# Half blocks, one mask for four column tiles, and a new order of loads in a first attention

## What was changed

- Max units and score units are cut in half blocks of 64 rows, two column tiles of TensorE. One unit is now one PSUM bank of four tiles of 128 columns; the mask is added by two matmuls of 512 columns on the column tiles. A pass has 8 max units in place of 16, and one runs with each score unit. VectorE no longer masks any of them.
- The values are summed from half blocks too, the two halves in different PSUM banks. ScalarE copies the one half out and VectorE adds the other to it (`add_half`).
- The first stack's keys are loaded in nine loads, three after each part's store.
- The weight products, and VectorE's copies of them, come after the first pass's maxima; the first score unit waits for them.

```diff
@@ -476,14 +477,11 @@
 
             return PASSES[i // NS] + (i % NS,)
 
-        def masked_by_vector(u):
-            return u % 2 == 1
-
         def stack_loads(k):
-            return 16 * (8 + 7 * (k // 4))
-
-        MAX_UNITS = 2 * KT
-        MAX_AHEAD = 3 * KT
+            return 16 * (8 + (6 if k % 4 == 0 else 0) + 7 * (k // 4))
+
+        MAX_UNITS = KT
+        MAX_AHEAD = 3 * KT // 2
 
         @block.sync
@@ -536,9 +534,8 @@
             sp.dma_start(bsb[:], bp).then_inc(s_cst, 16)
             sp.dma_start(vsb[:], vp).then_inc(s_cst, 16)
             sp.dma_start(csb[:, n_first:CN], cp[:, n_first:CN]).then_inc(s_cst, 16)
+            constant_rows(0)
             sp.dma_start(wsb[:, w_first:WN], wp[:, w_first:WN]).then_inc(s_w, 16)
-            for k in range(3):
-                constant_rows(k)
 
             def rope_load(i):
@@ -558,6 +555,11 @@
                              scr_q[b, i, g].rearrange("d h s -> d (h s)").unsqueeze(1).broadcast_to([D, 3, G * S]))\
                     .then_inc(w_st[k % 4], 16)
 
+            def load_key_part(k, part, i):
+                b, g = PASSES[k]
+                sp.dma_start(stacks[k % 4][1][3 * D * i + part:3 * D * (i + 1):3].rearrange("p h s -> p (h s)"),
+                             scr_k[b, g, :, part].rearrange("d h s -> d (h s)")).then_inc(w_st[k % 4], 16)
+
             def load_keys(k, i):
                 b, g = PASSES[k]
                 sp.dma_start(stacks[k % 4][1][3 * D * i:3 * D * (i + 1)].rearrange("p h s -> p (h s)"),
@@ -590,29 +593,25 @@
 
             def window_attention():
                 store_part(0, 0, 0)
-                store_part(0, 1, 0)
-                store_part(0, 0, 1)
-                sp.wait_ge(s_sq[0], 16)
-                load_queries(0, 0)
-                store_part(0, 1, 1)
-                store_part(0, 0, 2)
-                store_part(0, 1, 2)
-                for i in (1, 2):
+                for i in range(3):
+                    store_part(0, 1, i)
+                    if i < 2:
+                        store_part(0, 0, i + 1)
                     sp.wait_ge(s_sq[i], 16)
                     load_queries(0, i)
-                sp.wait_ge(s_scr[0], 16 * 3)
-                for i in range(3):
-                    load_keys(0, i)
+                    sp.wait_ge(s_sk[i], 16)
+                    for j in range(3):
+                        load_key_part(0, i, j)
                 sp.wait_ge(w_st[0], stack_loads(0))
                 load(1)
                 for i in range(3):
                     for t in range(2):
                         store_part(1, t, i)
-                sp.wait_ge(s_scr[1], 16 * 6)
                 load_max(0)
                 load(2)
                 load(3)
                 load_max(1)
+                sp.wait_ge(s_scr, 16 * 6)
                 for k in range(4, len(PASSES)):
                     load(k)
                     load_max(k - 2)
@@ -826,28 +825,25 @@
 
                 for i in range(3):
                     act.wait_ge(s_sq[i], 16)
-                for b in range(B):
-                    act.wait_ge(s_scr[b], 16 * (6 if b else 3))
+                    act.wait_ge(s_sk[i], 16)
+                act.wait_ge(s_scr, 16 * 6)
 
                 def copy_half(k, half):
                     b, g = PASSES[k]
                     act.wait_ge(q["pv"], 2 * k + 1 + half)
                     nc.scalar.activation(half_out[g // 2][:, b * S + half * CH:b * S + (half + 1) * CH],
-                                         bank(6 + half), ACT.Copy).then_inc(q["oc"], 1)
+                                         bank(6 + half), ACT.Copy).then_inc(w_oc, 1)
 
                 for n in range(KT * len(PASSES)):
                     k, st, hd = n // KT, n % KT // G, n % G
                     act.wait_ge(q["sc"], n + 1)
                     if k and hd == 0:
                         act.wait_ge(q["pv"], 2 * k - 1 + st)
-                    src = ps[:, 2 * (n % 2):2 * (n % 2) + 2, 0:2 * W_A]
-                    dst = prob[:, st, hd].rearrange("p (a s) -> p a s", a=2)[:, :, 0:2 * W_A]
-                    nc.scalar.activation(dst, src, ACT.Exp, scale=SCALE).then_inc(q["ex"], 1)
+                    nc.scalar.activation(prob[:, st, hd], bank(n % 2), ACT.Exp, scale=SCALE).then_inc(q["ex"], 1)
+                    if k % 2 and n % KT == 6:
+                        copy_half(k, 0)
                     if k and k % 2 == 0 and n % KT == 2:
-                        copy_half(k - 1, 0)
                         copy_half(k - 1, 1)
-                    if n == KT * len(PASSES) - 2:
-                        copy_half(k, 0)
                 reciprocal_guess(AW, 0)
                 copy_half(len(PASSES) - 1, 1)
                 reciprocal_guess(AW, 1)
@@ -1166,6 +1162,26 @@
                         nc.vector.tensor_copy(vd[:, 4 * c:4 * c + 4], bank(c).rearrange("p (t e) -> p t e", t=4))\
                             .then_inc(q["vf"], 1)
 
+            def weight_copies():
+                for k in range(2):
+                    dve.wait_ge(s_fa, k + 1)
+                    nc.vector.tensor_copy(nsq[:, k, 0:128], ps[:, k, 0:128]).then_inc(s_fb, 1)
+                dve.wait_ge(s_fa, 3)
+                nc.vector.tensor_copy(fm[:], ps[:, 2, 0:128]).then_inc(s_fb, 1)
+                dve.wait_ge(s_fa, 4)
+                for k in range(2):
+                    nc.vector.tensor_copy(by_head(g_kv[:, k * P:(k + 1) * P]),
+                                          shared_key(ps[:, 3, 32 * k:32 * k + 32]))
+                nc.vector.tensor_copy(g_kv[:, 2 * P:], ps[:, 3, 64:96]).then_inc(s_fb, 1)
+                dve.wait_ge(s_fa, 5)
+                nc.vector.tensor_copy(rb[:], ps[:, 6, 0:2]).then_inc(s_fb, 1)
+                dve.wait_ge(s_fa, 6)
+                for k, name in enumerate(OUT_WEIGHTS):
+                    ins = nc.vector.tensor_copy(w_(name), ps[:, 7, k * P:(k + 1) * P])
+                ins.then_inc(s_fb, 1)
+                dve.wait_ge(s_w, 16)
+                nc.vector.tensor_tensor(w_("sf_w"), w_("sf_w"), w_("sf_m"), ALU.mult).then_inc(s_fb, 1)
+
             def window_maxima():
 
                 def step(k):
@@ -1186,26 +1202,32 @@
                     nc.vector.tensor_tensor(mxp[:, k % 2, 2], mxt[:, k % 2, 1], mxp[:, k % 2, 1], ALU.subtract)\
                         .then_inc(w_n, 1)
 
+                def add_half(k, half):
+                    b, g = PASSES[k]
+                    dve.wait_ge(w_oc, k + half)
+                    lo = 0 if half else HB
+                    cols = half_out[g // 2][:, b * S + half * CH + lo:b * S + (half + 1) * CH]
+                    nc.vector.tensor_tensor(cols, bank(2 + half)[:, lo:CH], cols, ALU.add).then_inc(q["oc"], 1)
+
                 for m in range(MAX_UNITS * len(PASSES)):
                     k, u = m // MAX_UNITS, m % MAX_UNITS
                     dve.wait_ge(w_s, m + 1)
-                    if masked_by_vector(u):
-                        if m >= 4:
-                            dve.wait_ge(w_m, m - 3)
-                        for j in range(2):
-                            ins = nc.vector.tensor_tensor_reduce(
-                                out=masked[:, (m // 2) % 2, j], in0=bank(4 + m % 2)[:, j * W_A:(j + 1) * W_A],
-                                in1=c_("band_q"), scale=1.0, scalar=NEG, op0=ALU.add, op1=ALU.max,
-                                accum_out=mxq[:, k % 2, 2 * u + j:2 * u + j + 1])
-                        ins.then_inc(w_m, 1)
-                    else:
-                        nc.vector.tensor_reduce(mxq[:, k % 2, 2 * u:2 * u + 2],
-                                                bank(4 + m % 2)[:, 0:2 * W_A].rearrange("p (t s) -> p t s", t=2),
-                                                AX.X, ALU.max).then_inc(w_m, 1)
+                    nc.vector.tensor_reduce(mxq[:, k % 2, 4 * u:4 * u + 4],
+                                            bank(4 + m % 2).rearrange("p (t s) -> p t s", t=4),
+                                            AX.X, ALU.max).then_inc(w_m, 1)
                     if u == MAX_UNITS - 1:
                         step(k)
-                    if k == len(PASSES) - 1 and u == KT:
+                        if k == 0:
+                            weight_copies()
+                    n = m - MAX_AHEAD
+                    if n > 0 and n // KT % 2 == 1 and n % KT == 5:
+                        add_half(n // KT, 0)
+                    if n > KT and n // KT % 2 == 0 and n % KT == 1:
+                        add_half(n // KT - 1, 1)
+                    if k == len(PASSES) - 1 and u == KT // 2:
                         first_numerators(AW)
+                for half in range(2):
+                    add_half(len(PASSES) - 1, half)
 
             def group_mask(g):
                 return c_("group")[:, g:g + 1]
@@ -1609,35 +1613,55 @@
                     ins = mm(o[:, tt * r:(tt + 1) * r], z[:, (4 * c + tt) * P:(4 * c + tt + 1) * P], wv)
                 return ins
 
+            def weight_products():
```

(131 more changed lines are left out.)

## What the kernel has to compute

```python
qb, kb, vb = (t.reshape(b, h, s // 64, 64, d) for t in (q, k, v))
k2 = concat([previous block of kb, kb], axis=3)      # 128 keys for 64 queries
v2 = concat([previous block of vb, vb], axis=3)
scores = einsum('bhnqd,bhnkd->bhnqk', qb, k2) / sqrt(d)
delta = qi - kj + 64
valid = (delta >= 0) & (delta <= 64) & (key exists)
p = softmax(where(valid, scores + slope[h] * delta, -inf))
out = einsum('bhnqk,bhnkd->bhnqd', p, v2)
```

## Where the time went without the edit

| | |
|---|---|
| time, median of 3 runs | 1088.47 us (1081.61 to 1089.74) |
| profiled execution: time, span | 1088.91 us, 1085.6 us |
| TensorE busy | 986.0 us (91%) |
| VectorE, ScalarE busy | 568.1 us, 557.1 us |
| weight products on TensorE begin, and end | 32.68 us, 39.45 us |
| first attention's last sum of values begins | 187.74 us |
| windows 120 to 140 us: TensorE, VectorE, ScalarE busy | 18.37, 13.35, 9.93 us |
| the same, granted TensorE clock, DMA share | 1.00, 0.45 |
| windows 46 to 62 us: granted TensorE clock | 0.50 |
| windows 82 to 100 us: granted TensorE clock | 0.91 |
| chain that ended last: TensorE, VectorE, ScalarE, DMA | 74%, 9%, 8%, 4% |

### Its profile

How to read it: one execution, slowest core, us unless ns; L and a number is a source line. 1 busy time by engine, 2 the same in 40 slices (tenths; PEclk the granted TensorE clock), 3 DMA queues, 4 the chain that set the end, 5 groups by cost and what they waited for, 6 DMA issues and landing times.

```text
span 1085.6 us, 22121 instructions
## 1 busy us (share of the span) xinstructions
PE 986.0 (91%) x9464; PEld 455.1 (42%) x9464; DVE 568.1 (52%) x1126; ACT 557.1 (51%) x767; POOL 147.7 (14%) x164
## 2 busy tenths in 40 slices
PE   7578998989999998997989798997999999999898
PEld 3345665343333334685333243443433333344343
DVE  4465763473333437566555544555666666524454
ACT  5113445468999985643555562227454554455121
POOL 3300101023100101211001031000123223004000
PEclk9569999999999999757999899999999999998999
DMA  9653311001000000000000007510000000001841
GB/s 298 162 141 88 84 31 43 0 1 41 2 2 2 2 2 0 3 4 4 1 0 1 0 2 144 133 36 1 1 2 2 2 2 2 1 1 26 160 112 56
DMA packets 18809, 43.27 MB, mean 40 GB/s; under 512 B 5324, under 2 KB 5772, under 8 KB 17164
## 3 DMA queue, kind: packets, MB, share of 16 engines
q1 hardware_dynamic: 18712, 41.87, 15.9%
HBM read 37.07 MB, written 4.55 MB: 38 GB/s over the span
## 4 chain that ended last, share of the span: by engine, by line
PE 74%; DVE 9%; ACT 8%; DMA 4%; issue 3%; SPq 1%; POOL 0%; DVEq 0%; POOLq 0%
PE ps L1584 73%; DMA stf<-scr_w 1%; ACT nrr L799 1%; ACT nrr L797 1%; DMA stf<-aux 1%; SPq L518 1%; DVE mxq L1202 1%; DVE masked L1196 1%; ACT work L1047 1%; DMA stf<-scr_k 1%; DVE work L1156 1%; DVE work L1538 1%; ACT work L1041 0%; DMA x<-in_x 0%; ACT nrr L786 0%
## 5 line engine op out<-in xcount | busy, mean ns | idle before, releaser
L1584 PE MATMUL ps<-rq,stf 32*64 32x512 f32 (+4 forms) x4096 | 209.9, 466 | 3.0 <-ACT hz L950 1.6
L1584 PE MATMUL ps<-work,vbuf 64*32 64x96 f32 (+8 forms) x3200 | 201.6, 404 | 2.4 <-issue 1.3
L1584 PE MATMUL ps<-hz,wsb 128*128 128x512 f32 (+1 forms) x352 | 161.1, 618 | 4.0 <-ACT nsq L788 3.5
L906 ACT ACTIVATE work<-ps 128x1024 f32<-128x1024 f32 x144 | 139.4, 1022 | 13.4 <-PE ps L1584 10.2
L1584 PEld LDWEIGHTS ps<-rq,stf 32*64 32x64 f32 x4096 | 99.3, 150 | 107.0 <-issue 85.0
L1584 PEld LDWEIGHTS ps<-work,vbuf 128*32 128x32 f32 (+1 forms) x3200 | 72.7, 120 | 117.3 <-issue 65.1
L968 ACT ACTIVATE work<-ps 128x1024 f32<-128x1024 f32 x72 | 73.6, 1023 | 75.7 <-PE ps L1584 75.7
L845 ACT ACTIVATE work<-ps 128x768 f32<-128x768 f32 x64 | 51.6, 811 | 99.8 <-PE ps L1584 99.7
L1584 PE MATMUL ps<-work,wsb 128*128 128x512 f32 (+1 forms) x176 | 90.6, 610 | 10.4 <-DVE work L1473 7.7
L1584 PEld LDWEIGHTS ps<-hz,wsb 128*128 128x128 f32 (+1 forms) x352 | 62.2, 190 | 83.4 <-issue 68.2
L1016 ACT ACTIVATE work<-ps 128x512 f32<-128x512 f32 x48 | 28.7, 597 | 124.4 <-PE ps L1584 124.4
(11 more groups left out here) (195 smaller groups left out, 1247.1 us busy)
## 6 DMA issues: line engine op xcount, KB each, us to landing
stf<-scr_w SPq DMA_DIRECT2D x128, 128.0 KB, 4.0
wsb<-in_w SPq DMA_DIRECT2D x1, 3440.0 KB, 21.5
stf<-scr_k SPq DMA_DIRECT2D x12, 204.0 KB
stf<-scr_q SPq DMA_DIRECT2D x12, 192.0 KB
csb<-in_c SPq DMA_DIRECT2D x1, 2099.0 KB, 9.2
rq<-in_rq SPq DMA_DIRECT2D x2, 1024.0 KB, 5.1
scr_q<-work SPq DMA_DIRECT2D x6, 256.0 KB, 7.0
scr_k<-work SPq DMA_DIRECT2D x6, 256.0 KB, 6.2
```

The source lines that it names most:

```text
L906: nc.scalar.activation(probs_of(n)[:, 2 * k:2 * k + 2].rearrange("p h s -> p (h s)"), two(slot(2 * n + k)), ACT.Exp, scale=SCALE).then_inc ...
L1584: return nc.tensor.matmul(o, l, r, start=start, stop=stop, skip_group_check=True)
```

## Forecast, written ahead of the run

The prediction took TensorE to bound the first attention. Columns 17, values 6, gaps 7 and start 1 made about 31 us less, of which later stacks' loads take back a few: 1060 us, range 1041 to 1079 us.

## Timing with the edit

The kernel now needs 1.4% less time.

Over 20 runs of each kernel the changed kernel took 1072.41 us (median; 1064.03 to 1082.63), the kernel before 1087.79 us (1081.61 to 1092.13). The ratio is 0.9855, with a 95% interval of 0.9838 to 0.9871: 1.45% or some 16 us faster, within the stated range of 1041 to 1079 us and about half of the 28 us that were forecast. The slowest run of the changed kernel (1082.63 us), more than 1.5% above its fastest, counts as slow and is left out of the ratio. The profiled execution took 1072.35 us; its span is 1070.2 us.

The account below looks back on a forecast made before the run.

Parts of the forecast that it names:

- TensorE bounds the stage: First attention: TensorE sets the time, busy 18.37 of 20 us between 120 and 140 us; VectorE, next, 13.35 us.
- The sizes of columns and values: First attention's passes: 5,120 fewer columns save about 2.1 us a pass; half passes of values fall from 1.40 to 1.0 us.
- Over eight passes: First attention: fewer columns save 17 us over eight passes, shorter sums of values 6 us over 16 half passes.
- the loads of later stacks: First attention: loads of later stacks, needed sooner, take back a few us of the 31 us saved.
- the adds: Sums of values: adds of halves, waiting for ScalarE's copies, give back some of the gap saving; no size of their own.
- 7 us for the gaps: First attention: of 2.5 us of gaps a pass, VectorE's masked maxima go; 7 us net counted.
- The start: Before the first score units: loading by parts saves perhaps 1 us; shorter units save about 8, weight products add 7.
- The rival, half clock: First attention stays at half clock: passes about 16.5 us, kernel about 1104 us; chance of slower by over 1% 0.09.

## Afterwards

### Why the prediction was right in direction and half wrong in size

**Main cause.** The kernel is 1.45% faster (ratio 0.9855, 0.9838 to 0.9871; some 15.8 us) because TensorE has less to do in a pass of the first attention: its busy time fell from 13.50 to 10.15 us, and the pass from 14.53 to 11.67 us. Half blocks alone, with the old start, were 10.8 us faster than before; the new start alone 4.4 us. With all masks streamed twice, so that TensorE is busy 13.45 us a pass again, 13.7 of the 15.8 us are gone (0.9981, 0.9957 to 1.0006), although VectorE keeps its lighter work and the start is the new one. That score units and value sums both have their share is read from rows; the two were not run apart.

**TensorE bounds the stage.** Right, but with slack. Giving VectorE most of its old load back (9.35 us in a pass, where it has 7.1 to 7.2) cost 2.7 us; giving TensorE its old load back cost 13.7 us. But the columns put back were worth 27 us of streaming, so about half of them hid in waits that were there.

**The sizes of columns and values.** The forecast counted 2.1 us a pass for fewer columns and 0.7 us for shorter sums of values, 2.9 us together; the steady pass became 2.86 us shorter. That the sums agree is in part luck: a half pass of values fell from 1.40 to 1.09 us and not to the 1.0 us estimated, which gives 0.6 us a pass, and 0.1 us came from the gaps. Two column tiles of 64 do run side by side at full rate: masks of 1,024 columns together take 0.22 us, where 384 columns alone took 0.16 us.

**Over eight passes.** Too much, though the forecast saw part of it: it let the loads of later stacks take back "a few" of its 31 us. The max units of the third pass wait for its stack of queries and keys, which landed at 74.44 us where it had landed at 76.05, though its loads were issued 7.7 us earlier; what TensorE saves before that turns into a wait (7.47 us for 2.68). From there to the end of the stage the kernel saves 18.5 us. Of these, 4.8 us lie before the second sum of values, where the kernel before had waited 3.39 us for maxima and then run at half clock. The seven passes up to the last sum give 16.8 us, 2.4 us each in the mean; the last two, with few or no max units left to shorten, save only 0.5 and 1.1 us. From the last sum to the end of the stage 3.1 us are lost again (14.6 us for 11.5): TensorE waits 1.5 us there for the added half and 1.1 us for VectorE, which does the add first, where it had waited 0.7 us for ScalarE's copy; and a run of f32 matmuls took 4.64 us for 3.32. The forecast had named the adds, without a size of their own. The longer matmuls are not theirs: whole blocks with the new start had them too (4.79 us) and took 13.1 us for this stretch.

**7 us for the gaps.** This is the term that was most mis-sized. The gaps were to shrink with VectorE's masked maxima. Counted as the pass less its columns and its values, they fell by 0.1 us a pass, where 0.9 us was counted; TensorE's idle time in a steady pass even rose, from 1.03 to 1.52 us. VectorE's maxima still make it wait (7.3 us in the stage, 8.1 before), and the waits for the maxima to land, after transposition, splitting and transfer, went from 5.2 to 11.2 us. With the max units two units further ahead and their transposition two score units earlier, these waits fell to 4.3 us and the kernel took 7.5 us less (ratio to before 0.9786, 0.9753 to 0.9819; 3.5 to 11.5 us by the intervals). So time was to be had from the order of the work; that it is the time the forecast had counted here is not shown, since in the one profiled execution the stage was shorter by 3.45 us alone, and the third stack had landed 3.68 us earlier.

**The start.** The forecast held that the shorter units and the moved weight products would cancel, with 1 us from loading by parts. The first keys came 3.45 us earlier, and the weight products took 4.4 us on the path (50.59 to 54.98 us, granted clock 1.00) where 7 had been counted from 6.77 us at clock 0.50. At the third stack 1.6 us were left of that. Timed alone on whole blocks the new start gave 4.4 us (ratio 0.9960, 0.9939 to 0.9980): there the third stack's first unit started as before (75.86 us), and what went was the wait of 3.39 us for the second pass's maxima and the half clock after it.

**The rival, half clock.** It did not come for the stage as a whole. The clock was 1.00 from 82 to 140 us, and full clock first came 22 us earlier than before the change; it was at half again from 61.5 to 64.5 and from 74.44 to 78.8 us, each time after a wait. The reason given, that these units stream the array without gaps, was not tested by a run of its own.

**What stays open.** In the profiled executions the stage was 20.1 us shorter, the span 15.4 us. The stretch from the second norm to the end of the third attention, whose code is the same, took 311.3 us in the execution before and 314.9 after. In the six experiments it took 313.9 to 318.7 us: 314.8 with the new start on whole blocks, 314.1 with half blocks alone. So it is not half blocks that lengthen it, and it varies by more than the difference; but the kernel before has the shortest of all eight, and whether it has a small steady advantage there, these single executions can't tell.

### What to carry to other kernels

Count a saving per pass only over the passes that nothing else holds back: find the load that the first passes wait for, and start counting where it lands. When a pass gets shorter, list the latencies that have to fit into it (here transposition, splitting and a transfer) and lengthen the lead with it, else the saved time comes back as a wait. To test which engine sets a pass, put its old work back alone, as masks streamed twice or maxima taken twice, and compare the two prices.

### What the runs showed of the hardware

TensorE's clock rose much earlier with the half blocks. Max units of the first pass, changed kernel:

```profile
42.89 0.64 PE L1588 MATMUL ps<-bsb 128*64 128x512 bf16 x2 [11.87 <-DMA stf<-scr_k]
43.29 0.67 PE L1588 MATMUL ps<-stf 88*64 88x128 bf16 x8
...
47.02 0.63 PE L1588 MATMUL ps<-stf 88*64 88x128 bf16 x8
47.45 0.46 PE L1588 MATMUL ps<-bsb 128*64 128x512 bf16 x2
47.74 0.39 PE L1588 MATMUL ps<-stf 88*64 88x128 bf16 x8
48.45 0.41 PE L1588 MATMUL ps<-bsb 128*64 128x512 bf16 x2 [0.32 <-DVE mxq L1215]
```

Pairs of masks take 0.64 to 0.67 us up to 46.59 us and 0.41 us from 48.45 us on: 1.2 and 2.4 GHz. In the window from 46 to 60 us the granted clock is 0.94, where the kernel before has 0.50 from 46 to 62 us; there TensorE paused 0.33 us for VectorE in every pair of units, and its units came to full length only at 69.7 us. It is the half blocks that brought this forward: alone, with the old start, they came to full length 4.6 us after their first unit, as here (45.57 to 50.13 us), and whole blocks with the new start, which pause 0.33 us as before, only at 72.3 us. The pauses themselves were not changed alone.

Longer waits cost the clock again. After the wait of 2.47 us for the first maxima, which ended at 60.53 us, the units ran at the slow level from 61.5 to 64.5 us (clock 0.59 from 60.5 to 64.6 us), and after the wait of 7.47 us from 74.44 to 78.8 us. With all masks streamed twice a wait of 2.30 us at the same place was followed by no slow stretch.
